# Layer 1 of a packed graph network: rows brought to the edges as three bf16 pieces, and no bf16 copy of the row one-hots

## The diff under test

The copy of SI to bf16 is left out; the transposing matmuls take as weights the upper 16 bits of each float32 word of SI (every second bf16 element). In the gather of L782 the weights are likewise the upper halves of SJ, and g_r is split into three bf16 pieces whose sum is g_r: 30 bf16 matmuls, three accumulated into each tile, stand where ten float32 ones stood. GpSimd makes the pieces with five operations for each graph, and they go through device memory in place of the float32 g_r (96 KB for 64 KB).

```diff
-def shorten_rows(act, s, K, pos, late):
-    n = 8 * K + pos
-    act.wait_ge(s.si_ok, n + 1)
-    if late:
-        act.wait_ge(s.s_mm, 3 * n)
-    act.copy(s.SIb[:, :], s.SI[:, pos % 4, :].bitcast(F32)).then_inc(s.sib_ok, 1)
...
+def upper(words):
+    return words.bitcast(BF16)[:, 1::2]
...
-def transpose_rows(pe, e, s, bank, k):
+def transpose_rows(pe, e, s, bank, pos, k):
     for j in tiles(k):
-        m = pe.matmul(bank[:, P * (j - 4 * k):P * (j - 4 * k) + P], s.SIb[:, P * j:P * j + P], e.identb[:, :],
+        m = pe.matmul(bank[:, P * (j - 4 * k):P * (j - 4 * k) + P], upper(s.SI[:, pos % 4, P * j:P * j + P]), e.identb[:, :],
                       start=True, stop=True)
...
-                        sp.wait_ge(s.hi_ok, 2 * n - 4)
-                        sp.dma_start(e.gr_v[:, m, :], grs[:, b, :]).then_inc(gr_out[b], 16)
+                        sp.wait_ge(piece_ok, n - 2)
+                        sp.dma_start(e.gr_v[:, m, :].rearrange("p (c f) -> p c f", f=P), grp3[:, b, :, :]).then_inc(gr_out[b], 16)
...
+                q = Steps(pool, seq_g)
+                for n in range(B):
+                    b = n % 2
+                    pool.wait_ge(s.hi_ok, 2 * n + 2)
+                    if n >= 2:
+                        pool.wait_ge(gr_out[b], 16 * (n // 2))
+                    q.add(pool.tensor_copy(grp3[:, b, 0, :], grs[:, b, :]))
+                    q.wait()
+                    q.add(pool.tensor_tensor(grest[:, 0, :], grs[:, b, :], grp3[:, b, 0, :], ALU.subtract))
+                    q.wait()
+                    q.add(pool.tensor_copy(grp3[:, b, 1, :], grest[:, 0, :]))
+                    q.wait()
+                    q.add(pool.tensor_tensor(grest[:, 1, :], grest[:, 0, :], grp3[:, b, 1, :], ALU.subtract))
+                    q.wait()
+                    pool.tensor_copy(grp3[:, b, 2, :], grest[:, 1, :]).then_inc(piece_ok, 1)
...
-                            for j in tiles(k):
+                            for j, c in itertools.product(tiles(k), range(3)):
                                 d = pe.matmul(ring[k][:, P * (j - 4 * k):P * (j - 4 * k) + P],
-                                              SJl[:, mb, P * j:P * j + P], grl[:, mb, :], start=True, stop=True)
+                                              upper(SJl[:, mb, P * j:P * j + P]), grl[:, mb, c, :],
+                                              start=(c == 0), stop=(c == 2))
...
-                        pe.wait_ge(s.sib_ok, g + 1)
                         pe.wait_ge(s.sj_ok, 3 * g + 2)
...
-                        shorten_rows(act, s, K, pos + 1, inner or g >= 1)
...
-                            act.wait_ge(gr_out[(pos + 1) % 2], 16 * (4 * K + (pos + 1) // 2))
+                            act.wait_ge(piece_ok, g - 1)
                         act.copy(grs[:, (pos + 1) % 2, :], pair_bank(pos, 1)[:, P:2 * P]).then_inc(s.hi_ok, 1)
```

More of the change, by code:

```diff
@@ L1 @@
+import itertools
 from contextlib import ExitStack
@@ L556, in layer1_packed @@
         s.SI = sb("SI", [P, 4, ECAP], F32R)
-        s.SIb = sb("SIb", [P, ECAP], BF16)
         s.slots = 4
@@ L570, in layer1_packed @@
         grs = sb("grs", [P, 2, P])
-        grl = sb("grl", [P, 2, P])
+        grp3 = sb("grp3", [P, 2, 3, P], BF16)
+        grest = sb("grest", [P, 2, P])
+        grl = sb("grl", [P, 2, 3, P], BF16)
         vv = sb("vv", [P, 2, CHUNK])
@@ L583, in layer1_packed @@
         s.after_ok = sem("after_ok")
-        s.sib_ok = sem("sib_ok")
         s.c_ok = sem("c_ok")
@@ L601, in layer1_packed @@
         sit_out = [sem(f"sit_out{b}") for b in range(2)]
+        seq_g = sem("seq_g")
+        piece_ok = sem("piece_ok")
         gr_out = [sem(f"gr_out{b}") for b in range(2)]
@@ L698, in step @@
                         sp.dma_start(SJl[:, b, :], e.sj_v[:, m, :]).then_inc(sj_in[b], 16)
-                        sp.dma_start(grl[:, b, :], e.gr_v[:, m, :]).then_inc(gr_in[b], 16)
+                        sp.dma_start(grl[:, b, :, :], e.gr_v[:, m, :].rearrange("p (c f) -> p c f", f=P)).then_inc(gr_in[b], 16)
                         sp.dma_start(SITl[:, b, :, :], e.sit_v[:, m, :].rearrange("p (j i) -> p j i", i=P)).then_inc(sit_in[b], 16)
@@ L811, in step @@
                     if N:
-                        pe.wait_ge(s.sib_ok, g + 1)
                         pe.wait_ge(s.sj_ok, 3 * g + 2)
-                        transpose_rows(pe, e, s, ring[1], 0)
+                        transpose_rows(pe, e, s, ring[1], pos + 1, 0)
                         pe.wait_ge(s.sj_ok, 3 * g + 3)
-                        transpose_rows(pe, e, s, ring[2], 1)
-                        transpose_rows(pe, e, s, ring[0], 2)
+                        transpose_rows(pe, e, s, ring[2], pos + 1, 1)
+                        transpose_rows(pe, e, s, ring[0], pos + 1, 2)
                 every_step(pe, step, LAG + 6)
@@ L869, in step @@
                         act.copy(wt[:, mb, :, P:W], aT[:, :, HEADS * r:HEADS * (r + 1)]).then_inc(wa_ok, 1)
-                    if N:
-                        shorten_rows(act, s, K, pos + 1, inner or g >= 1)
                     if soft(n, 5):
@@ L1992, in adjacency_stack @@
         e.sit_v = nc.dram_tensor("sit_d", [B, P, ECAP], F32, kind="Internal").ap().rearrange("b p e -> p b e")
-        e.gr_v = nc.dram_tensor("gr_d", [B, P, P], F32, kind="Internal").ap().rearrange("b p f -> p b f")
+        e.gr_v = nc.dram_tensor("gr_d", [B, P, 3 * P], BF16, kind="Internal").ap().rearrange("b p f -> p b f")
         e.si_v = nc.dram_tensor("si_d", [B, P, ECAP], F32, kind="Internal").ap().rearrange("b p e -> p b e")
```

## The program it belongs to

```python
g_l = (h @ W_l.T).reshape(b, n, H, F)
g_r = (h @ W_r.T).reshape(b, n, H, F)
g_sum = g_r[:, :, None, :, :] + g_l[:, None, :, :, :]
e = jnp.einsum('bijhf,f->bijh', jax.nn.leaky_relu(g_sum, SLOPE), w_attn)
e = jnp.where(mask == 0, -jnp.inf, e * mask)
a = jax.nn.softmax(e, axis=2)
attn_res = jnp.einsum('bijh,bjhf->bihf', a, g_r)
out = jax.nn.leaky_relu(attn_res.reshape(b, n, H * F), SLOPE)
```

## The kernel as it stood

| | before |
|---|---|
| median of 3 runs | 1467.58 us (1466.62 to 1469.48) |
| profiled execution, its own time | 1467.18 us |
| span of the profile | 1465.5 us |
| TensorE matmul busy | 1370.2 us, 93% of the span |
| TensorE weight load busy | 1154.1 us, 79% |
| VectorE busy | 1150.3 us, 78% |
| ScalarE busy | 999.2 us, 68% |
| GpSimd busy | 121.0 us, 8% |
| mean granted TensorE clock | 0.976 of full speed |

### One profiled run, no edit

One profiled execution on the slowest core, in us unless ns is written; L12 is line 12 of the kernel. 1 busy time (PEld: TensorE's weight loads), 2 busy tenths in 40 slices (PEclk: granted clock), 3 DMA queues, 4 the chain that ended last, 5 costly groups with the idle time before them and its releaser, 6 DMA issues. The chain is left out here.

```text
span 1465.5 us, 27752 instructions
## 1 busy us (share of the span) xinstructions
PE 1370.2 (93%) x9135; PEld 1154.1 (79%) x9194; DVE 1150.3 (78%) x2223; ACT 999.2 (68%) x2538; POOL 121.0 (8%) x259
## 2 busy tenths in 40 slices
PE   7984999999999999999999988799999999999867
PEld 6873666888888888888888887588888888888767
DVE  5875778787878878878788564589998989898967
ACT  5754878656566666666666421688888888888746
POOL 2011000000000000000000000000010001001176
PEclk9997999999999999999999999899999999999979
DMA  5202768878888888778788775788777877887234
GB/s 146 88 22 93 279 262 312 304 294 293 301 306 289 303 292 302 286 290 302 293 303 300 253 244 194 320 301 278 270 273 273 281 267 275 276 277 269 93 102 129
DMA packets 137586, 367.63 MB, mean 251 GB/s; under 512 B 12896, under 2 KB 71904, under 8 KB 137440
## 3 DMA queue, kind: packets, MB, share of 16 engines
q1 hardware_dynamic: 137440, 365.81, 70.3%
HBM read 231.54 MB, written 134.22 MB: 250 GB/s over the span
## 5 line engine op out<-in xcount | busy, mean ns | idle before, releaser
L967 DVE TENSOR_TENSOR b_wt<-bank,b_aT 128x512 f32<-128x512 f32 (+1 forms) x192 | 109.4, 599 | 99.2 <-PE bank L782 92.5
L1147 PE MATMUL wide<-W2c,c_h 128*128 128x128 f32 x1280 | 173.9, 275 | 3.0
L1147 PEld LDWEIGHTS wide<-W2c,c_h 128*128 128x128 f32 x1280 | 170.2, 193 | 3.3
L735 PE MATMUL wide<-b_vv,put_w 128*128 128x512 f32 (+1 forms) x384 | 170.9, 526 | 1.9 <-DVE b_vv L916 0.3
L757 PEld LDWEIGHTS bank<-b_wt,b_SITl 128*128 128x128 f32 x1280 | 156.4, 190 | 16.0 <-DVE b_wt L967 12.0
L757 PE MATMUL bank<-b_wt,b_SITl 128*128 128x136 f32 x1280 | 160.1, 280 | 9.4 <-DVE b_wt L967 9.4
L916 DVE TENSOR_TENSOR b_vv<-duo,b_vv 128x512 f32<-128x512 f32 (+1 forms) x192 | 114.1, 600 | 61.1 <-ACT b_vv L837 60.5
L782 PE MATMUL bank<-b_grl,b_SJl 128*128 128x128 f32 x1280 | 153.4, 275 | 1.0 <-ACT b_aT L844 0.6
L782 PEld LDWEIGHTS bank<-b_grl,b_SJl 128*128 128x128 f32 x1280 | 148.7, 192 | 4.8 <-issue 4.1
L1277 DVE TENSOR_REDUCE c_var<-c_ysq 128x4 f32<-128x512 f32 (+1 forms) x192 | 113.5, 591 | 42.4 <-ACT c_ysq L1206 42.3
L837 ACT ACTIVATE b_vv<-duo 128x512 f32<-128x512 f32 (+1 forms) x192 | 101.1, 526 | 45.8 <-PE duo L512 44.6
(11 more groups left out here) (223 smaller groups left out, 3013.0 us busy)
## 6 DMA issues: line engine op xcount, KB each, us to landing
si_d<-b_SI SPq DMA_DIRECT2D x64, 640.0 KB, 2.9
sj_d<-b_SJ SPq DMA_DIRECT2D x64, 640.0 KB, 4.1
sit_d<-b_SIT SPq DMA_DIRECT2D x64, 640.0 KB, 5.3
b_SJl<-sj_d SPq DMA_DIRECT2D x64, 640.0 KB, 5.8
b_SITl<-sit_d SPq DMA_DIRECT2D x64, 640.0 KB, 6.0
c_SJ<-sj_d SPq DMA_DIRECT2D x64, 640.0 KB, 5.4
c_SI<-si_d SPq DMA_DIRECT2D x64, 640.0 KB, 6.6
c_SIT<-sit_d SPq DMA_DIRECT2D x64, 640.0 KB, 4.2
```

The lines of the kernel that those rows point to most:

```text
L735: pe.matmul(out, e.put_w[:, pos, :], vv[:, (pos + k) % 2, 0:width(k)], start=False, stop=(pos == R - 1)).then_inc(e_mm, 1)
L967: v.tensor_tensor(wt[:, mb, 4 * k:4 * k + rr, 0:P].rearrange("p r (h f) -> p r h f", h=HEADS), ring[k][:, 0:P * rr].rearrange("p (r h f) - ...
L1147: d = pe.matmul(bY[k][:, a:a + P], h[:, k, a:a + P], e.W2c[:, :], start=False, stop=(j == last))
```

## Timing with the edit

The edit saved 1.7% of the run time.

| | before | after |
|---|---|---|
| median | 1467.10 us (1465.88 to 1469.48, 4 runs) | 1442.13 us (1440.75 to 1444.06, 4 runs) |
| ratio to before | 1 | 0.9828, 95% interval 0.9816 to 0.9841 |
| span of the profile | 1465.5 us | 1440.6 us |
| PE busy | 1370.2 us | 1335.4 us |
| ACT busy | 999.2 us | 923.1 us |

What follows compares the result with a forecast made beforehand. The prediction took TensorE to bound layer 1. From 1467.10 us it took 20 us for the shorter gather, gave back some 3 us for VectorE and counted nothing for ScalarE's copy: 1450 us, range 1438 to 1495 us.

Steps and rivals of the forecast that it cites:

- TensorE bounds layer 1: Layer 1, 500 to 600 us: TensorE busy all the time at full clock, VectorE at 81%, ScalarE at 66%.
- leaving out ScalarE's copy: ScalarE's copy of SI in layer 1: not on the path, so its removal was counted for nothing.
- The term for the gather: TensorE's gather in layer 1: 2.15 us float32 becomes 1.83 us bf16, 0.32 us less a graph, 20 us over 64.
- The 3 us taken off: Steps ending a group of four graphs or running softmax scans: VectorE cannot follow, so some 3 us less gain.
- The way to the slower side: Gather and transposes: strided weights load at float32 pace, 1.55 us a graph, ending near 1567 us; any slowdown had chance 0.25.
- GpSimd's five operations: GpSimd's new chain: at most about 0.43 us each, some 2 us in a step of nearly 12, wanted only steps later.

## Review

### Why the prediction was right, and where its sizes were off

The main cause: between about 250 and 820 us TensorE is the full engine, and the change shortens its stream. The gather of g_r took 2.15 us for a graph as ten float32 matmuls and takes 1.64 us as thirty bf16 ones; the steps with all the work became shorter by just that, 11.65 to 11.14 us. With the gather alone changed, and ScalarE's copy kept, the kernel took 1440.53 us, all of the gain; with a fourth bf16 matmul added to each tile it took 1475.11 us, none of it.

- That TensorE bounds layer 1 and leaving out ScalarE's copy is worth nothing was right. With the copy alone left out the kernel took 1469.36 us against 1467.94 us for the kernel before, run beside it, with 10 of 100 us less work on ScalarE. If anything the copy's absence costs a little: 1.4 us there, and 1.6 us between the kernel with the gather alone changed and the kernel after. Both lie within the spread of the runs.
- The term for the gather, 0.32 us saved for a graph, was too small: 0.51 us was measured. The prediction took the price of a bf16 matmul from the ten weight loads of the transposes, 0.61 us, divided by ten. But such a window runs from the first start to the last end, and its last load sticks out by its own length: (0.61 - 0.097) / 9 = 0.057 us from start to start. The gather's distance from its first matmul to the next group gives 0.055 us. In part luck brought the forecast nearer than this term: 64 times 0.51 us is 33 us, and 25 us came, since the ends of layer 1 and the start of layer 2 gave less or took some back, for which the prediction had no term.
- The 3 us taken off for steps in which VectorE has no slack did not appear. Steps with the softmax's transposes gained 0.53 us, nearly all others 0.50 to 0.51 us. VectorE's wait for the gather, before it multiplies by the attention, went from 11.1 to 8.5 us in 120 us; it was not used up.
- The way to the slower side, that weights taken from every second 16-bit element load at the pace of float32 words, fell: 98 ns for a load, against 97 ns dense and 192 ns for float32, and 0.055 us from matmul to matmul. The Trainium skill, "TensorE: Matmul & The Clock Gate", section "Weight-path perf modes — Fast Weight Load (FWL) and DoubleRow", lists the read pattern of its fast weight load as "packed or strided"; the trace agrees in that the stride cost nothing, though it does not tell whether these loads are of that kind. The same page, section "Back-to-back issue gap", gives about 81 ns for each matmul of 128 columns in a stream of loads and matmuls; here the measurement decides, 55 ns.
- GpSimd's five operations, which split g_r into its pieces, were sized at 2 us from at most 0.43 us each, and took 1.77 + 0.52 + 3 x 0.29 = 3.2 us. They are off the path in the steps with all the work. They cost 0.17 us in each of the first steps, which have no gather, by making a scan on VectorE longer, 0.65 us for 0.48 us; TensorE waits for VectorE there (1.6 us in five steps, 0.2 us before). Those steps took 7.70 us in the three kernels with pieces and 7.53 us in the two without.

The account of the two profiles closes. The first steps lost about 2 us to GpSimd, and in the profile before one of them was longer by 1.6 us, in which the granted clock stood at 0.50, the lower level of 1.2 GHz, from 202 to 204 us, after TensorE had stood idle for 1.9 us. In the profile after, TensorE stood idle as long in that step and the clock stayed at 1.00; why it fell in the one and not in the other is not shown. The 49 full steps gave 25.0 us. The last steps gave 4.1 us: an ordinary one became shorter by 0.42 us, not 0.51, since TensorE then waits for VectorE's last multiply, 0.81 us where it was 0.67 us, and longer waits ahead of some gathers took about 2 us of it back. These rows are from the timeline of the kernel after, in those last steps (the bracket is the idle time and what ended it):

```profile
811.44 2.58 PE L771 MATMUL bank<-b_wt,b_SITl 128*128 128x136 f32 x20 [0.81 <-DVE b_wt L979]
813.87 1.84 PE L796 MATMUL bank<-b_grl,b_SJl 128*128 128x128 bf16 x30
...
816.51 2.58 PE L771 MATMUL bank<-b_wt,b_SITl 128*128 128x136 f32 x20 [0.81 <-DVE b_wt L979]
```

The start of layer 2 took 3.5 us back, mostly in a wait for a transfer: 3.0 us where it was 0.5. The two kernels profiled with ScalarE's copy had the short wait and the three without it waits of 2.0 to 3.0 us; what makes it longer is not shown.

### What to carry to other kernels

Where TensorE is full, one float32 matmul can be worth replacing by three bf16 ones if one operand is exact in bf16, as a one-hot is, and an engine with slack can split the other: here 0.215 us went to 0.164 us for a tile of 128 by 128. The upper halves of float32 words serve as bf16 weights in place, at no cost that shows in the load (98 ns for 97), so no copy is needed; but a copy on an engine that has slack buys nothing when it is taken away (1469.36 us for 1467.94). Take the price of a short instruction from start to start over a long run, not from the length of a window divided by its count.

### What the runs showed of the hardware that was not expected

GpSimd and VectorE slow each other: an operation of GpSimd's that starts beside a long VectorE instruction with two inputs from SBUF ends only after it. The timelines of one early step after, of VectorE and of GpSimd:

```profile
189.31 0.42 DVE L467 TENSOR_TENSOR b_lo<-duo,b_hi 128x256 fp32r<-128x256 f32 x1
189.66 1.54 DVE L457 SCALAR_TENSOR_TENSOR b_SI<-number,end,b_after 128x1280 fp32r<-128x1280 f32 x1
191.12 0.66 DVE L436 TENSOR_TENSOR_SCAN b_number<-ones,first,b_ain 128x128 f32<-128x128 f32 x1
```

```profile
189.34 0.29 POOL L716 CAST b_grp<-b_grs 128x128 bf16<-128x128 f32 x1 [4.24 <-ACT b_grs L903]
189.72 1.77 POOL L718 TENSOR_TENSOR b_grest<-b_grs,b_grp 128x128 f32<-128x128 f32 x1
191.55 0.30 POOL L720 CAST b_grp<-b_grest 128x128 bf16<-128x128 f32 x1
```

GpSimd's subtraction starts just after VectorE's selection (L457, two inputs from SBUF) and ends only after it, 1.77 us later. In one step of the 64 it started first, and there the rows are:

```profile
246.47 1.65 DVE L457 SCALAR_TENSOR_TENSOR b_SI<-number,end,b_after 128x1280 fp32r<-128x1280 f32 x1
248.04 0.50 DVE L436 TENSOR_TENSOR_SCAN b_number<-ones,first,b_ain 128x128 f32<-128x128 f32 x1
```

```profile
246.35 0.43 POOL L718 TENSOR_TENSOR b_grest<-b_grs,b_grp 128x128 f32<-128x128 f32 x1
246.84 1.43 POOL L720 CAST b_grp<-b_grest 128x128 bf16<-128x128 f32 x1
```

The subtraction took 0.43 us and the selection 1.65 us in place of 1.54; GpSimd's cast that followed, which reads one tile, was the one that lasted until after the selection, 1.43 us for its usual 0.30. So the long times do not belong to the subtraction as such. GpSimd's copy beside L467, which has one input from PSUM, took its usual 0.29 us.

The scan that VectorE takes up next lasts 0.66 us in the ordinary step, where it lasted 0.48 us in the kernel before. With the pieces kept and ScalarE's copy put back it took 653 ns, and without pieces and without the copy 479 ns, so it is the pieces that lengthen it; which port or unit the two share is not shown by these runs. The Trainium skill, "SBUF — State Buffer", section "Who interferes with whom", says that a VectorE instruction with two inputs from SBUF contends with a GpSimd instruction that reads SBUF, over a shared pair of ports that one of them holds at a time; the trace agrees with that for the selection, beside which both a subtraction and a cast were held up.
